# Input transfers regrouped, one copy moved ahead of another and one set of products cut in two, in an attention and mixture-of-experts kernel

**Trace summary.** The page is one execution under the profiler, slowest core; times in us unless marked ns, Lnnn a source line. Parts: engine busy times, 40 slices in busy tenths (PEclk is TensorE's granted clock), DMA queues, the critical chain, the costliest instruction groups (busy, mean ns, idle before and its releaser), DMA issues.

```text
span 83.7 us, 1310 instructions
## 1 busy us (share of the span) xinstructions
PE 78.8 (94%) x443; PEld 63.4 (76%) x443; DVE 59.0 (70%) x186; ACT 35.6 (43%) x76; POOL 21.1 (25%) x28
## 2 busy tenths in 40 slices
PE   5999799999999999999999999999999999999940
PEld 5988576686797858868887678869877588699930
DVE  0198798999699879983799869906994099178040
ACT  6005858913920486627202596327004851190000
POOL 2050609139910451060001730230003300600000
PEclk9999999999999999999999999999999999999999
DMA  0698997000000000030000000030000000300003
GB/s 20 178 222 319 330 396 321 4 4 0 8 0 0 0 0 0 0 125 12 0 0 0 0 0 0 0 125 0 0 4 8 0 0 0 125 0 0 0 8 117
DMA packets 1878, 4.87 MB, mean 58 GB/s; under 512 B 208, under 2 KB 720, under 8 KB 1744
## 3 DMA queue, kind: packets, MB, share of 16 engines
q1 hardware_dynamic: 1728, 4.52, 15.3%
q10 hardware_dynamic: 144, 0.28, 1.3%
HBM read 3.75 MB, written 1.05 MB: 57 GB/s over the span
## 4 chain that ended last, share of the span: by engine, by line
PE 83%; DMA 9%; ACT 2%; DVE 1%; DVEq 1%; issue 0%
PE ps_hid L663 8%; PE ps_hid L665 8%; PE ps_hid L664 8%; PE ps_y L718 7%; PE ps_y L720 7%; PE ps_y L719 7%; DMA w<-in_w 5%; PE ps_hid L693 4%; DMA x<-in_x 4%; PE ps_a L771 2%; PE ps_t L823 2%; PE ps_b L771 2%; PE ps_t L820 2%; PE ps_b L809 2%; PE ps_a L805 2%; PE ps_t L752 2%
## 5 line engine op out<-in xcount | busy, mean ns | idle before, releaser
L439 DVE SCALAR_TENSOR_TENSOR hid_lo<-ps_hid,unit_rest,hid_hi 128x512 fp32r<-128x512 f32 x32 | 22.5, 745 | 10.6 <-ACT hid_hi L352 10.6
L352 ACT ACTIVATE hid_hi<-ps_hid 128x512 fp32r<-128x512 f32 x32 | 16.5, 609 | 6.3 <-PE ps_hid L693 6.3
L663 PE MATMUL ps_hid<-xT_hi,w_hi 128*128 128x512 f32 x28 | 11.5, 411 | 0.2 <-DVE hid_lo L439 0.2
L665 PE MATMUL ps_hid<-xT_hi,w_lo 128*128 128x512 f32 x28 | 11.1, 396 | 0.0
L664 PE MATMUL ps_hid<-xT_lo,w_hi 128*128 128x512 f32 x28 | 11.1, 395 | 0.0
L718 PE MATMUL ps_y<-hid_hi,w_hi 128*128 128x512 f32 x24 | 10.2, 427 | 0.0
L720 PE MATMUL ps_y<-hid_lo,w_hi 128*128 128x512 f32 x24 | 9.5, 396 | 0.0
L719 PE MATMUL ps_y<-hid_hi,w_lo 128*128 128x512 f32 x24 | 9.5, 395 | 0.0
L304 POOL TENSOR_TENSOR sc_lo<-sc,sc_hi 128x512 fp32r<-128x512 f32 x4 | 5.2, 1292 | 13.4 <-ACT sc_hi L379 13.4
L374 ACT ACTIVATE route<-ps_t 128x512 fp32r<-128x512 f32 x3 | 1.8, 600 | 14.1 <-PE ps_t L783 14.1
L281 POOL TENSOR_TENSOR rstd<-var_eps,minus_half 128x4 f32<-128x4 f32 x3 | 3.0, 1009 | 15.2 <-DVE var_eps L454 15.2
(11 more groups left out here) (145 smaller groups left out, 166.2 us busy)
## 6 DMA issues: line engine op xcount, KB each, us to landing
w<-in_w SPq DMA_DIRECT2D x2, 512.0 KB, 4.8
x_byT<-in_xT SPq DMA_DIRECT2D x1, 1024.0 KB, 9.2
x<-in_x SPq DMA_DIRECT2D x1, 768.0 KB, 7.2
outT_d<-outT SPq DMA_DIRECT2D x3, 256.0 KB, 2.5
early<-in_early ACTq DMA_DIRECT2D x1, 273.5 KB, 2.8
x<-in_x SPq DMA_DIRECT2D x1, 256.0 KB, 3.1
outT_d<-outT SPq DMA_DIRECT2D x2, 128.0 KB, 2.1
late<-in_late SPq DMA_DIRECT2D x1, 184.5 KB, 4.5
```

Source lines behind the costliest of these rows:

```text
L352: act.activation(hid_hi[:, b, :], hid_bank(k), ACT.Relu).then_inc(hid_hi_ready, 1)
L439: dve.scalar_tensor_tensor(hid_lo[:, b, :], hid_bank(k), unit_rest[:, b, 0:1].bitcast(F32), hid_hi[:, b, :].bitcast(F32), ALU.max, ALU.sub ...
L663: pe.matmul(acc, w1_hi[:, w], cols(xT_hi, g), start=True, stop=False)
L665: pe.matmul(acc, w1_lo[:, w], cols(xT_hi, g), start=False, stop=False)
```

**Starting point.**

| what | value |
|---|---|
| device time, median of 3 runs | 85.2 us (85.0 to 85.3) |
| the profiled execution: its own time; its span | 85.54 us; 83.7 us |
| TensorE matmul busy | 78.8 us (94%), 443 matmuls |
| VectorE, ScalarE, GpSimd busy | 59.0, 35.6, 21.1 us |
| granted TensorE clock | 1.00 over the span |
| mean of one warm-up matmul (L829, 128x128) | 418 ns |
| chain that ended last, by engine | PE 83%, DMA 9%, ACT 2%, DVE 1% |
| DMA rate in the first seven slices of 2.1 us | 20, 178, 222, 319, 330, 396, 321 GB/s |
| HBM read, written | 3.75 MB, 1.05 MB |

**Computes.**

```python
xn = layernorm(x)
# attention, without a softmax; M[i, j] = 0.99**(i-j) for i >= j, else 0
qkv = xn @ W_qkv.T + b_qkv
q, k, v = jnp.split(qkv, 3, axis=-1)
att = (jnp.einsum('bqd,bkd->bqk', q, k) / sqrt(128) * M) @ v
# 32 experts of 32 hidden features; each token takes the one with the top logit
idx = jnp.argmax(xn @ router_w.T + router_b, axis=-1)
y_all = relu(relu(xn @ w1 + b1) @ w2 + b2)        # for every expert
return x + att + y_all[idx, token]
```

**Patch.** The two tables of small inputs (`early` and `late`) become one, `small`, issued where `early` was. The first four blocks of w1 have a transfer of their own; the other four blocks and w2 are one transfer, `weights`; the mask and the other x are one, `later`. The tile views follow (`x_tile`, `w1_cols`, `w2_cols`), and waits on the removed semaphores go. ScalarE waits for `weights` ahead of the second split of w1. `evacuate_x(1)` moves ahead of `scores_hi(0)` on ScalarE. The first half of the rest product moves ahead of `hidden(0, 4)` on TensorE.

```diff
@@ buffers
-        early = sb("early", [P, A_W])
-        late = sb("late", [P, L_W])
-        mask = sb("mask", [P, SEQ])
+        small = sb("small", [P, L_W])
+        w1_first = sb("w1_first", [P, QUAD * P])
+        weights = sb("weights", [P, (NB - QUAD) * P + NB * D])
+        later = sb("later", [P, SEQ + TOK - GT])
+        mask = later[:, 0:SEQ]
@@ SyncE
-            sp.dma_start(x[:, 0:GT], x_d[:, 0:GT]).then_inc(x0_in, 16)
+            sp.dma_start(x_first[:], x_d).then_inc(x0_in, 16)
             sp.wait_ge(x0_in, 16)
-            sp.dma_start(w1[:], w1_d).then_inc(w1_in, 16)
-            sp.dma_start(late[:], late_d).then_inc(late_in, 16)
-            sp.dma_start(w2[:], w2_d).then_inc(w2_in, 16)
-            sp.dma_start(mask[:], mask_d).then_inc(mask_in, 16)
-            sp.dma_start(x[:, GT:], x_d[:, GT:]).then_inc(xrest_in, 16)
+            sp.dma_start(w1_first[:], w1_d).then_inc(w1_in, 16)
+            sp.dma_start(weights[:], weights_d).then_inc(weights_in, 16)
+            sp.dma_start(later[:], later_d).then_inc(later_in, 16)
             sp.dma_start(x_byT[:], xT_d).then_inc(xT_in, 16)
@@ ScalarE
-            act.dma_start(early[:], early_d).then_inc(early_in, 16)
+            act.dma_start(small[:], small_d).then_inc(small_in, 16)
...
-            act.wait_ge(late_in, 16)
-            act.activation(b1_hi[:], late[:, L_B1:L_UNIT], ACT.Copy).then_inc(b1_ready, 1)
-            act.activation(unit_hi[:], late[:, L_UNIT:L_W], ACT.Copy).then_inc(b1_ready, 1)
-            act.activation(b2_parts[:], late[:, L_B2:L_B1], ACT.Copy).then_inc(b2_hi_ready, 1)
-            act.activation(w1_hi[:, w1_rest], w1[:, w1_rest], ACT.Copy).then_inc(w1_hi_ready, 1)
+            act.activation(b1_hi[:], small[:, L_B1:L_UNIT], ACT.Copy).then_inc(b1_ready, 1)
+            act.activation(unit_hi[:], small[:, L_UNIT:L_W], ACT.Copy).then_inc(b1_ready, 1)
+            act.activation(b2_parts[:], small[:, L_B2:L_B1], ACT.Copy).then_inc(b2_hi_ready, 1)
+            act.wait_ge(weights_in, 16)
+            act.activation(w1_hi[:, w1_rest], w1_cols(w1_rest), ACT.Copy).then_inc(w1_hi_ready, 1)
             act.wait_ge(u_ready, 1)
             evacuate_keys(0)
             evacuate_route(0)
-            act.wait_ge(w2_in, 16)
...
-                    scores_hi(0)
                 if g < last:
                     evacuate_x(n)
-                if g > 0:
-                    scores_hi(g)
+                scores_hi(g)
@@ TensorE
-            def rest_product():
-                wait(pe, unit_ready, 1)
-                wait(pe, w2_hi_ready, 2)
-                for b in range(NB):
+            def rest_product(q):
+                if q == 0:
+                    wait(pe, unit_ready, 1)
+                wait(pe, w2_hi_ready, q + 1)
+                for b in range(q * QUAD, (q + 1) * QUAD):
...
+                if g == 0:
+                    rest_product(0)
                 hidden(g, 4)
                 hidden(g, 5)
                 if g == 0:
-                    rest_product()
+                    rest_product(1)
                 hidden(g, 6)
                 hidden(g, 7)
```

More of the change, by code:

```diff
@@ L54 @@
 A_W = A_ROW + VW
-L_ROW = 0
+L_ROW = A_W
 L_DESC = L_ROW + VW
@@ L89, in wait, with build @@
         eng.wait_ge(sem, value)
-def build(nc, x_d, xT_d, early_d, late_d, w1_d, w2_d, mask_d, out_d):
+def build(nc, x_d, xT_d, small_d, w1_d, weights_d, later_d, out_d):
     with ExitStack() as ctx:
@@ L101, in sem @@
             return ctx.enter_context(nc.semaphore(name))
-        early = sb("early", [P, A_W])
-        late = sb("late", [P, L_W])
-        mask = sb("mask", [P, SEQ])
+        small = sb("small", [P, L_W])
[3 more added lines that the diff above has]
+        mask = later[:, 0:SEQ]
         ident_bf = sb("ident_bf", [P, P], BF16)
-        w1 = sb("w1", [P, E * H])
         w1_hi = sb("w1_hi", [P, E * H], F32R)
         w1_lo = sb("w1_lo", [P, E * H], F32R)
-        w2 = sb("w2", [P, NB * D])
         w2_hi = sb("w2_hi", [P, NB * D], F32R)
         w2_lo = sb("w2_lo", [P, NB * D], F32R)
-        row_w = early[:, A_ROW:A_W]
-        row_b = late[:, L_ROW:L_DESC]
+        row_w = small[:, A_ROW:A_W]
+        row_b = small[:, L_ROW:L_DESC]
         g_hi = sb("g_hi", [P, D], F32R)
@@ L134, in build @@
         rest_back = sb("rest_back", [P, 1])
-        x = sb("x", [P, TOK])
+        x_first = sb("x_first", [P, GT])
         xT_hi = sb("xT_hi", [P, TOK], F32R)
@@ L177, in build @@
         ps_b = ps("ps_b")
-        x0_in, xrest_in, xT_in = [sem(name) for name in ("x0_in", "xrest_in", "xT_in")]
-        early_in, late_in, mask_in = [sem(name) for name in ("early_in", "late_in", "mask_in")]
-        w1_in, w2_in = [sem(name) for name in ("w1_in", "w2_in")]
+        x0_in, later_in, xT_in = [sem(name) for name in ("x0_in", "later_in", "xT_in")]
+        small_in, w1_in, weights_in = [sem(name) for name in ("small_in", "w1_in", "weights_in")]
         out_stored = sem("out_stored")
@@ L218, in cols, with x_tile, w1_cols, w2_cols @@
             return t[:, bass.ts(n, GT)]
+        def x_tile(n, t):
+            if n == 0:
+                return x_first[:, t * P:(t + 1) * P]
+            return later[:, SEQ + (n - 1) * GT + t * P:SEQ + (n - 1) * GT + (t + 1) * P]
+        def w1_cols(w):
+            if w.stop <= QUAD * P:
+                return w1_first[:, w]
+            return weights[:, w.start - QUAD * P:w.stop - QUAD * P]
+        def w2_cols(w):
+            return weights[:, (NB - QUAD) * P + w.start:(NB - QUAD) * P + w.stop]
         def half(t, h):
@@ L309, in split_w1 @@
                 wait(pool, w1_hi_ready, min(piece, 1) + 1)
-                pool.tensor_tensor(w1_lo[:, w], w1[:, w], w1_hi[:, w].bitcast(F32),
+                pool.tensor_tensor(w1_lo[:, w], w1_cols(w), w1_hi[:, w].bitcast(F32),
                                    ALU.subtract).then_inc(w1_lo_ready, 1)
@@ L315, in split_w2 @@
                 wait(pool, w2_hi_ready, piece + 1)
-                pool.tensor_tensor(w2_lo[:, w], w2[:, w], w2_hi[:, w].bitcast(F32),
+                pool.tensor_tensor(w2_lo[:, w], w2_cols(w), w2_hi[:, w].bitcast(F32),
                                    ALU.subtract).then_inc(w2_lo_ready, 1)
@@ L395, in _ @@
             w1_early, w1_rest = slice(0, W1_ENDS[0] * P), slice(W1_ENDS[0] * P, E * H)
-            act.activation(w1_hi[:, w1_early], w1[:, w1_early], ACT.Copy).then_inc(w1_hi_ready, 1)
+            act.activation(w1_hi[:, w1_early], w1_cols(w1_early), ACT.Copy).then_inc(w1_hi_ready, 1)
             act.wait_ge(xT_late_ready, 1)
@@ L408, in _ @@
             evacuate_route(0)
-            act.wait_ge(w2_in, 16)
             w2_early, w2_late = slice(0, W2_ENDS[0] * D), slice(W2_ENDS[0] * D, NB * D)
-            act.activation(w2_hi[:, w2_early], w2[:, w2_early], ACT.Copy).then_inc(w2_hi_ready, 1)
+            act.activation(w2_hi[:, w2_early], w2_cols(w2_early), ACT.Copy).then_inc(w2_hi_ready, 1)
             for g in range(NG):
@@ L416, in _ @@
                 if g == 0:
-                    act.activation(w2_hi[:, w2_late], w2[:, w2_late], ACT.Copy).then_inc(w2_hi_ready, 1)
+                    act.activation(w2_hi[:, w2_late], w2_cols(w2_late), ACT.Copy).then_inc(w2_hi_ready, 1)
                     value_hi(0)
@@ L443, in norm_sums @@
                 for t in range(NT):
-                    part = dve.bn_stats(stats[:, t, :], x[:, n * GT + t * P:n * GT + (t + 1) * P])
+                    part = dve.bn_stats(stats[:, t, :], x_tile(n, t))
                 part.then_inc(stats_step, 1)
@@ L459, in norm_stats_first @@
                 for t in tiles:
-                    part = dve.bn_stats(stats[:, t, :], x[:, t * P:(t + 1) * P])
+                    part = dve.bn_stats(stats[:, t, :], x_tile(0, t))
                 part.then_inc(stats_step, 1)
@@ L473, in norm_apply @@
                 for t in tiles:
-                    dve.tensor_scalar(xn[:, t, :], x[:, n * GT + t * P:n * GT + (t + 1) * P],
+                    dve.tensor_scalar(xn[:, t, :], x_tile(n, t),
                                       mv[:, t, 0:1], rstd[:, t:t + 1], ALU.subtract,
@@ L495, in build_gate @@
                                   b1_hi[:].bitcast(F32).unsqueeze(1).broadcast_to(shape),
-                                  late[:, L_GATE:L_B2].unsqueeze(2).broadcast_to(shape),
+                                  small[:, L_GATE:L_B2].unsqueeze(2).broadcast_to(shape),
                                   ALU.min).then_inc(gate_ready, 1)
@@ L525, in rank_top @@
                 dve.tensor_tensor(rank[:], is_top[:],
-                                  late[:, L_DESC:L_GATE].unsqueeze(1).broadcast_to([P, NT, E]),
+                                  small[:, L_DESC:L_GATE].unsqueeze(1).broadcast_to([P, NT, E]),
                                   ALU.mult).then_inc(argmax_step, 1)
@@ L542, in mask_scores @@
                     dve.scalar_tensor_tensor(sc0[:, s, :], ps_a[:, s * SEQ:(s + 1) * SEQ],
-                                             lean[:, 2 * s:2 * s + 1], mask[:],
```

(48 more changed lines are left out.)

**Outcome.** New time over old: 0.9907, so faster.

The changed kernel took 84.67 us (median of 15 runs, 83.74 to 85.09) where the kernel before took 85.19 us (84.96 to 85.65). The ratio is 0.9907, with a 95% interval of 0.9882 to 0.9932: about 0.8 us faster. Every ratio in this document is one of means, without the runs that lie over about 1.5% above the fastest of their kernel; here these are four of the changed kernel's fifteen, 85.04 to 85.09 us, at the same granted clock as the others, and by the medians of all runs the gain is 0.5 us.

What follows compares the result with a forecast made beforehand. TensorE's almost unbroken chain of products from about 9 us was taken to set the end, so only its start and gaps count: 85.2 + 0.15 - 0.2 - 0.24 = 84.9 us, range 84.4 to 85.8 us.

Steps and rivals of the forecast that it cites:

- the gaps: TensorE's idle places behind the first expert products: 0.2 us gained at the rest product, 0.24 us at group 1's row products.
- the start comes 0.6 - 0.45 = 0.15 us later: First expert products on TensorE: 0.6 us lost to the larger set-up transfer, 0.45 us gained from w1, so 0.15 us later.
- The 0.45 us of the sum: TensorE before the first expert products: row products end at 8.85 us, expert products begin at 9.30 us; start 0.45 us sooner.
- The 0.6 us: Set-up products behind the small-input transfer: 184.5 KB more cost 0.6 to 0.8 us, taken as 0.6 us.
- The page's mean rate over a slice: Rate of 222 to 319 GB/s in the set-up transfer's stretch, used to price the added 184.5 KB at 0.6 to 0.8 us.
- the 0.24 us of idle time read before: TensorE at the set-up products: they were said to stand 0.24 us behind the 273.5 KB transfer, which took 2.8 us.
- the halved rest product: Half of the rest product runs where TensorE idled 0.19 us for hid_lo: 0.2 us gained.
- the row products of group 1: On TensorE, they start unwaited as x is copied ahead of the scores' split: 0.79 us becomes 0.55 us, 0.24 us gained.
- The weights: They land about when they did, 10 us, and ScalarE has over a microsecond of slack there.
- The way to slower: Longer idling behind the warm-up delays TensorE's faster pace past the row products, 1.6 us of work: about 86.5 us, 15% chance.

**Why the prediction was wrong.**

**The outcome and its main cause.** The forecast was 84.9 us, 0.3 us faster; measured was 0.8 us faster (0.5 us by the medians of all runs). The main cause is that w1's landing no longer holds the start of the first expert products: with the regrouped transfers alone the kernel was 0.48 us faster (ratio 0.9944; 0.15 us by the medians), and with everything but w1 whole again only 0.3% faster. The rest is the gaps: with the two reorderings alone it was 0.36 us faster (0.9958). In the profiles ScalarE's wait of 0.74 us for w1 is gone and the first expert products begin at 8.23 us instead of 9.30 us.

**The step that failed: the start comes 0.6 - 0.45 = 0.15 us later.** It came sooner: the transfers alone made the kernel 0.15 to 0.5 us faster and not 0.15 us slower, and the first expert products began at 8.33 us in their profile, against 9.30 us in the profile of before and 8.84 us in that of the reorderings alone. The 0.45 us of the sum, TensorE's idle time behind the row products (values and logits), was right in kind, but not of every execution: with the reorderings alone, and so the old transfers, the profile shows w1 landed at 7.8 us and the start at 8.84 us, held by TensorE itself. The 0.6 us, the slide of the set-up behind the larger table, was wrong in size and in sign: the row products ended at 8.50 us, 0.35 us sooner than before, where the forecast had 9.45 us. Three things make it up in the two profiles; the shares of each in the timed runs weren't separated.

- The table landed 0.35 us later, not 0.6 us: 3.15 us for 458 KB against 2.8 us for 273.5 KB (3.1 to 3.4 us in the five profiles with the large table and the first x in its own tensor). The page's mean rate over a slice, at which the added 184.5 KB were priced, was too low for this transfer. Nor did the set-up slide by all of it: the 0.24 us of idle time read before is that of the weight load alone, and the warm-up products kept TensorE until 5.20 us, 0.14 us past the table's landing, so the first set-up products began 0.30 us later.
- The first x landed 0.3 us sooner. It now comes from a tensor of its own instead of out of rows of 8 KB; it took 2.6 to 2.8 us in the seven profiles with its own tensor and 3.1 us in the three without. The forecast didn't look at this line of the diff at all. Taken back alone in the changed kernel, it cost 1.2% and left the kernel 0.3% slower than before, with the half w1 landing at 9.1 us; given to the kernel before alone it was worth nothing (0.9999), as w1 of 512 KB still held ScalarE for 0.64 us. So the short w1 transfer paid only with this source for the transfer ahead of it, and the other way round.
- The set-up products ran at up to twice the pace, which with the sooner x gives back 0.7 us. PE rows of three timelines; of before:

```profile
5.15 0.80 PE L835 MATMUL ps_hid<-early 128*128 128x129 f32 x2
```

of after:

```profile
5.45 0.49 PE L846 MATMUL ps_hid<-small 128*128 128x129 f32 x2 [0.30 <-DMA small<-in_small]
```

of the changed kernel with w1 in one transfer:

```profile
5.39 0.80 PE L844 MATMUL ps_hid<-small 128*128 128x129 f32 x2 [0.19 <-DMA small<-in_small]
```

The same two products take 0.80 us or 0.49 us. From their start to the first row product it is 7.42 - 5.15 = 2.3 us at the slow pace and 7.02 - 5.45 = 1.6 us at the fast one. The faster pace couldn't have given this alone: the second pair of transposes needs x normalised, which VectorE finished at 6.79 us in after and at 7.12 us in before, just ahead of the row products in both. Both paces came with the large table, so nothing shows the pace to be the work of the change: as far as it goes, the profile of after is a lucky execution. All three pages give the granted clock as full over these slices, 2.4 GHz of its two levels of 1.2 and 2.4 GHz, so the pace is read from durations here.

**The gaps: the sum nearly right, in part by luck.** The forecast had 0.2 us for the halved rest product and 0.24 us for the row products of group 1, 0.44 us together; the two reorderings alone gave 0.36 us. In the profile of after the first is more than twice as large, 0.45 us, and the second as forecast, 0.24 us, but some 0.3 us goes into slower products that the forecast didn't have, by the times TensorE's new waits for the normalised x of group 1 and for the split of w2. The two misses nearly cancel.

**The weights: right on the landing, wrong on the slack.** The forecast had the weights landing at about 10 us; they did at 9.43 us in the profile of after. It gave ScalarE over a microsecond to spare ahead of the keys. That was the slack of before (1.12 us); as the keys came a microsecond sooner, the changed kernel had 0.19 us. In the kernel with the small tables in two transfers the weights landed late, at 11.06 us, and TensorE stood 0.98 us. With the second half of w1 on its own the slack was 1.17 us again, but the time (0.989 and 0.990 of before) couldn't be told from the changed kernel's.

**The way to slower** that was named, a later rise of TensorE's pace as it idles longer behind the warm-up, didn't show. In the profile of after it stood 0.30 us for the table and then ran at full pace; with the first x out of long rows it stood 0.88 us, with the second half of w1 in a transfer of its own 1.09 us, and did so too. A rarer execution of that kind isn't ruled out: no profile of the changed kernel's slowest runs was kept.

**What stays open.** The changed kernel spreads over 1.4 us, 83.74 to 85.09 us, where before had 0.7 us. The four kernels with both the short w1 transfer and the own tensor for the first x spread over 1.4 to 2.3 us, the other five over 0.5 to 1.1 us; over the runs that the ratios count it is 0.8 to 1.2 us against 0.5 to 1.1 us, so the change isn't shown to widen the spread. If it does, a reason would be that w1's landing hid what came ahead of it: the landing of the small table, and the point at which TensorE's pace rises. That point differed between profiles, from inside the warm-up (its 18 products took 3.64 us in one profile and 4.21 us in eight of ten) to about 6.9 us. This is argued from the profiles, not isolated. The Trainium skill, page "TensorE: Matmul & The Clock Gate", section "What's actually happening", says that the hardware watches TensorE's activity in a window that runs freely and doesn't start with the kernel, so that the point of the rise varies from run to run; the profiles agree on the variation, with 0.80 us and 0.49 us for the same two products started within 0.06 us of each other, while the granted clock on the page doesn't show the rise.

**What to carry to other kernels.**

A landing that holds a stretch hides what comes ahead of it; before pricing a change, remove that wait and work the whole stretch again with all its inputs, the slack of every engine behind it included, since slack read from the old trace shrinks by what the change gains. Read every line of a diff that touches a transfer, even one that only changes the source tensor: two changes that were each worth nothing or less without the other, a short first transfer and a source of its own for the one ahead of it, made the gain of the start together. And when the wait of one profile is priced, look whether another execution has it: this one was 0.45 us in one profile and absent in another of the same transfers. When transfers are joined, ask which engine then waits for the last byte and what stands behind it in its queue.

**What the runs showed of the hardware.**

- Where the first x was read from counted for more than its own transfer. As the first 2 KB of rows of 8 KB it took 3.1 us against 2.8 us in the changed kernel, and the transfers behind it were slower too. The page's rate line, GB/s in 40 slices of 2.1 us, of after:

```profile
GB/s 21 205 237 413 407 434 112 0 4 8 0 0 0 0 0 0 0 128 12 0 0 0 0 0 0 23 105 0 0 4 8 0 0 0 128 0 0 0 0 128
```

and of the kernel with the long rows:

```profile
GB/s 29 159 216 271 322 420 342 27 0 4 8 0 0 0 0 0 0 73 60 4 0 0 0 0 0 0 125 0 0 4 8 0 0 0 116 9 0 0 0 125
```

  In the fourth slice, when that x had long landed, it is 271 GB/s against 413 GB/s with the same transfers in flight. Why wasn't found; the input's size in memory changed along with the layout, and that wasn't separated. Nor is it general: with the transfers of before, w1 took 4.4 and 4.0 us behind the long rows and 4.5 us behind the own tensor, and in other kernels with the own tensor the fourth slice had as little as 309 GB/s. The timed runs show that the slowdown of this kernel is no chance of one profile: the fastest of its ten runs took 84.76 us, above the changed kernel's median.
- The same pair of small matmuls took 0.80 us or 0.49 us at the same place in the kernel, with a granted clock of full speed on the page.
- Joined transfers took quite different times with the same bytes ahead: the 768 KB of weights took 5.5 and 5.9 us in two kernels with the very same transfers, 6.7 us with the small tables in two, and 7.1 us with the first x out of long rows.
